# Expert slots in blocks of 256 tokens in place of tiles of 128

### Which function is being tuned?

```
gate_logits = einsum('bpd,de->bpe', x, W_gate)
top_w, top_idx = top_k(gate_logits, 2);  top_w = softmax(top_w)
for e in range(8):
    h = gelu(x @ W_in[e] + b_in[e])          # 256 -> 1024
    y = h @ W_out[e] + b_out[e]              # 1024 -> 256
    out = out + combine[..., e, None] * y
```

### What does the change do?

Slots are laid out in blocks of 256 in place of tiles of 128. An expert's slots begin at a multiple of 256, and 23 blocks (16 full ones and 7 left over) hold every case; that is room for 46 tiles. An up-product has 256 moving columns in place of 128 for one weight load. Each block has 48 down-products, 24 for each of its two halves. The hidden chunks lie in four PSUM banks (two chunks of 256 columns in each), used for every block, where before two tiles alternated in four banks. A turn of the loop has six blocks, so the table of offsets is read at four turn starts and once more behind the last, with eight registers each time. Two pieces of the later weights are split per block. The halves of the hidden layer lie in the room of `xT`, which nothing reads in this stage.

```diff
-GROUPS, PER_GROUP = 2, HC // 2
+GROUPS, PER_GROUP = 4, HC // 4
-SLOT_TILES = CHOICES * ALL_TILES + EXPERTS - 1
-TURN = 4
+WIDE = 2 * P
+BLOCKS_OF_SLOTS = CHOICES * B * SEQ // WIDE + EXPERTS - 1
+SLOT_TILES = 2 * BLOCKS_OF_SLOTS
+TURN = 6
...
-        hb = [ctx.enter_context(nc.psum_tensor(f"e_h{n}", [P, SEQ], F32)) for n in range(2 * GROUPS)]
+        hb = [ctx.enter_context(nc.psum_tensor(f"e_h{n}", [P, PER_GROUP, WIDE], F32)) for n in range(GROUPS)]
...
-                for c in range(KD):
-                    last = pe.transpose(tb[half][:, c * P:(c + 1) * P], xt[:, n, c * P:(c + 1) * P], k["ident"][:, :])
+                for s in range(2):
+                    pe.wait_ge(x_loaded[2 * half + s].sem, (j - half) * 8 + 16)
+                    for c in range(KD):
+                        last = pe.transpose(tb[half][:, c * WIDE + s * P:c * WIDE + (s + 1) * P], xt[:, 2 * half + s, c * P:(c + 1) * P],
+                                            k["ident"][:, :])
...
-                                last = pe.matmul(hb[half * GROUPS + g][:, n * P:(n + 1) * P], weights(ws, base + (c * HID + hc * P), P),
-                                                 xs[:, half, c * P:(c + 1) * P], start=first, stop=(ws == 1 and c == KD - 1))
+                                last = pe.matmul(hb[g][:, n, :], weights(ws, base + (c * HID + hc * P), P),
+                                                 xs[:, half, c, :], start=first, stop=(ws == 1 and c == KD - 1))
...
-                for hc in range(HC):
-                    for hs, ws in ((hh, 0), (hl, 0), (hh, 1)):
-                        last = pe.matmul(yb[half][:, 0:D], hs[:, half, hc * P:(hc + 1) * P], weights(ws, base + (W_IN + hc * D), D),
-                                         start=(hc == 0 and hs is hh and ws == 0), stop=(hc == HC - 1 and ws == 1))
+                for s in range(2):
+                    for hc in range(HC):
+                        for hs, ws in ((hh, 0), (hl, 0), (hh, 1)):
+                            last = pe.matmul(yb[half][:, s * D:(s + 1) * D], hs[:, half, hc, s * P:(s + 1) * P],
+                                             weights(ws, base + (W_IN + hc * D), D),
+                                             start=(hc == 0 and hs is hh and ws == 0), stop=(hc == HC - 1 and ws == 1))
```

More of the change, by code:

```diff
@@ L1323 @@
 CHOICES = 2
-GROUPS, PER_GROUP = 2, HC // 2
+GROUPS, PER_GROUP = 4, HC // 4
 ALL_TILES = B * TILES
-SLOT_TILES = CHOICES * ALL_TILES + EXPERTS - 1
-LAST = SLOT_TILES - 1
-TURN = 4
-TURNS = -(-SLOT_TILES // TURN)
-LAST_TURN = SLOT_TILES - (TURNS - 1) * TURN
+WIDE = 2 * P
+BLOCKS_OF_SLOTS = CHOICES * B * SEQ // WIDE + EXPERTS - 1
+SLOT_TILES = 2 * BLOCKS_OF_SLOTS
+LAST = BLOCKS_OF_SLOTS - 1
+TURN = 6
+TURNS = -(-BLOCKS_OF_SLOTS // TURN)
+LAST_TURN = BLOCKS_OF_SLOTS - (TURNS - 1) * TURN
 LAG = 2
@@ L1425, in _ @@
                       allow_small_or_imprecise_dtypes=True).then_inc(consts, 1)
-            pool.iota(threshold[:, :], pattern=[[P, ALL_TILES]], base=0, channel_multiplier=0,
+            pool.iota(threshold[:, :], pattern=[[WIDE, ALL_TILES]], base=0, channel_multiplier=0,
                       allow_small_or_imprecise_dtypes=True).then_inc(consts, 1)
@@ L1504, in _ @@
             chain.link(dve.tensor_reduce(base[:, :], above[:, 0, :, :], AX.X, ALU.add))
-            chain.do(dve.tensor_scalar(base_slot[:, :], base[:, :], float(P), None, ALU.mult))
+            chain.do(dve.tensor_scalar(base_slot[:, :], base[:, :], float(WIDE), None, ALU.mult))
             chain.link(dve.tensor_tensor(end[:, :], base[:, :], tiles_of[:, :], ALU.add))
@@ L1565, in experts @@
         xt = sb("xt", [P, X_BUFFERS, D])
[L1566 to L1571, removed]
-        hb = [ctx.enter_context(nc.psum_tensor(f"e_h{n}", [P, SEQ], F32)) for n in range(2 * GROUPS)]
+        xh = sb("xh", [P, 2, KD, WIDE], F16)
+        xl = sb("xl", [P, 2, KD, WIDE], F16)
+        hf = sb("hf", [P, HC, WIDE])
+        home = k["xT"][:, :, :].rearrange("p c t -> p (c t)").bitcast(F16).rearrange("p (a h t) -> p a h t", h=HC, t=WIDE)
+        hh, hl = home[:, 0:2, :, :], home[:, 2:4, :, :]
+        y = sb("y", [P, 2, 2, D])
+        hb = [ctx.enter_context(nc.psum_tensor(f"e_h{n}", [P, PER_GROUP, WIDE], F32)) for n in range(GROUPS)]
         yb = [ctx.enter_context(nc.psum_tensor(f"e_y{n}", [P, SEQ], F32)) for n in range(2)]
@@ L1623, in gather @@
                 if j >= X_BUFFERS:
-                    pool.wait_ge(x_low.sem, x_low.at(j - X_BUFFERS, 1) + 2)
+                    pool.wait_ge(x_low.sem, x_low.at(j // 2 - 2, 1) + 2)
                 pool.indirect_dma_start(xt[:, j % X_BUFFERS, :], None, x_rows,
@@ L1638, in _ @@
                 gather(j)
[L1639 to L1642, removed]
+            for j in range(2, BLOCKS_OF_SLOTS):
+                for s in range(2):
+                    gather(2 * j + s)
+                for n in range(2 * (j - 3), 2 * (j - 2)):
+                    if 0 <= n < PIECES:
+                        split_piece(n, n % 2)
         @block.tensor
@@ L1647, in weights, with turn_x @@
                 return m["w"][:, bass.ds(at + half * W_ALL, size)]
-            def turn_x(j, half, n):
+            def turn_x(j, half):
                 pe.wait_ge(x_low.sem, x_low.at(j, 1))
-                pe.wait_ge(x_loaded[n].sem, (j - n) * (16 // X_BUFFERS) + 16)
-                for c in range(KD):
-                    last = pe.transpose(tb[half][:, c * P:(c + 1) * P], xt[:, n, c * P:(c + 1) * P], k["ident"][:, :])
+                for s in range(2):
[3 more added lines that the diff above has]
+                                            k["ident"][:, :])
                 last.then_inc(x_turned.sem, 1)
@@ L1672, in down @@
                 pe.wait_ge(y_kept.sem, y_kept.at(j, 1))
-                pe.wait_ge(h_low.sem, h_low.at(j, 2 * GROUPS + GROUPS))
-                for hc in range(HC):
-                    for hs, ws in ((hh, 0), (hl, 0), (hh, 1)):
-                        last = pe.matmul(yb[half][:, 0:D], hs[:, half, hc * P:(hc + 1) * P], weights(ws, base + (W_IN + hc * D), D),
-                                         start=(hc == 0 and hs is hh and ws == 0), stop=(hc == HC - 1 and ws == 1))
+                pe.wait_ge(h_low.sem, h_low.at(j, GROUPS + GROUPS))
+                for s in range(2):
+                    for hc in range(HC):
[3 more added lines that the diff above has]
+                                             start=(hc == 0 and hs is hh and ws == 0), stop=(hc == HC - 1 and ws == 1))
                 last.then_inc(y_done.sem, 1)
@@ L1686, in turn @@
                     if not last or n < LAST_TURN - 1:
-                        turn_x(q * TURN + (n + 1), 1 - n % 2, (n + 1) % X_BUFFERS)
+                        turn_x(q * TURN + (n + 1), 1 - n % 2)
                     up(j, n % 2, bases[n + LAG])
             at = [pe.alloc_register(f"e_weights_at{n}") for n in range(TURN + LAG)]
-            turn_x(0, 0, 0)
+            turn_x(0, 0)
             turn(0, first=True)
@@ L1697, in _ @@
             for n in range(LAG):
-                j = SLOT_TILES - LAG + n
+                j = BLOCKS_OF_SLOTS - LAG + n
                 down(j, j % 2, bases[LAST_TURN + n])
@@ L1702, in _ @@
         def _(act):
-            act.sem_inc(gelu_done.sem, 2 * GROUPS)
+            act.sem_inc(gelu_done.sem, GROUPS)
             for half in range(2):
@@ L1709, in x_first @@
                 act.wait_ge(x_turned.sem, x_turned.at(j, 1))
-                act.copy(xh[:, half, :], tb[half][:, 0:D]).then_inc(x_high.sem, 1)
+                act.copy(xh[:, half, :, :].rearrange("p c t -> p (c t)"), tb[half][:, :]).then_inc(x_high.sem, 1)
             def gelu(j, half, e_at):
@@ L1717, in gelu @@
                         hc = g * PER_GROUP + n
-                        last = act.activation(hf[:, half, hc * P:(hc + 1) * P], hb[half * GROUPS + g][:, n * P:(n + 1) * P], ACT.Gelu,
+                        last = act.activation(hf[:, hc, :], hb[g][:, n, :], ACT.Gelu,
                                               bias=b_in[:, bass.ds(e_at + hc, 1)])
@@ L1723, in store_y @@
                 act.wait_ge(y_kept.sem, y_kept.at(j, 3))
-                act.dma_start(y_slots[bass.ds(j * P, P), :], y[:, half, :]).then_inc(y_stored[half].sem, 16)
+                rows = y_slots[bass.ds(j * WIDE, WIDE), :].rearrange("(s p) d -> p s d", p=P)
+                act.dma_start(rows, y[:, half, :, :]).then_inc(y_stored[half].sem, 16)
             def turn(q, first=False, last=False):
@@ L1743, in _ @@
             for half in range(2):
-                act.wait_ge(y_stored[half].sem, y_stored[half].at((SLOT_TILES - half + 1) // 2, 16))
+                act.wait_ge(y_stored[half].sem, y_stored[half].at((BLOCKS_OF_SLOTS - half + 1) // 2, 16))
         @block.vector
@@ L1748, in _ @@
             dve.sem_inc(x_low.sem, 2)
-            dve.sem_inc(h_low.sem, 2 * GROUPS)
+            dve.sem_inc(h_low.sem, GROUPS)
             dve.sem_inc(y_kept.sem, 2)
@@ L1759, in x_rest @@
```

(21 more changed lines are left out.)

### What did one profiled run look like?

The page is one execution under the profiler, slowest core; times in us unless marked ns, Lnnn a source line. Parts: engine busy times, 40 slices in busy tenths (PEclk is TensorE's granted clock), DMA queues, the critical chain, the costliest instruction groups (busy, mean ns, idle before and its releaser), DMA issues. The chain is left out here.

```text
span 1748.5 us, 27935 instructions
## 1 busy us (share of the span) xinstructions
PE 1449.6 (83%) x9456; PEld 845.8 (48%) x9485; DVE 884.0 (51%) x2018; ACT 548.7 (31%) x1103; POOL 323.4 (18%) x278
## 2 busy tenths in 40 slices
PE   7679999598873499999944659989899969899997
PEld 4346565355543478787723531333333324444544
DVE  3544451354435545444477459666565143636453
ACT  1023336111123233333322220645464622222221
POOL 0020000062217244444075210000000010101000
PEclk9879989788985699999956775998899989999999
DMA  6975310331206244444042056140400040000000
GB/s 156 196 170 80 109 44 2 124 124 51 69 12 204 73 136 135 135 135 124 25 154 62 24 97 92 74 49 13 61 1 1 1 197 1 12 0 12 0 12 12
DMA packets 73794, 130.22 MB, mean 74 GB/s; under 512 B 8723, under 2 KB 53644, under 8 KB 72428
## 3 DMA queue, kind: packets, MB, share of 16 engines
q1 hardware_dynamic: 64556, 114.58, 25.2%
q0 software_dynamic: 3408, 9.31, 2.4%
q10 hardware_dynamic: 5744, 5.18, 0.9%
HBM read 93.93 MB, written 34.73 MB: 74 GB/s over the span
## 5 line engine op out<-in xcount | busy, mean ns | idle before, releaser
L2474 DVE CUSTOM_DVE_ANT_0 c_masked<-c_bank,c_masks 128x512 f32<-128x512 f32 x256 | 165.5, 689 | 70.9 <-PE c_bank L2350 70.1
L2450 ACT ACTIVATE c_probs<-c_score 128x512 f32<-128x512 f32 x256 | 145.6, 602 | 106.0 <-PE c_score L2379 99.3
L1665 PE MATMUL e_h<-e_xh,m_w 128*128 128x128 f16 x1248 | 147.0, 225 | 0.1
L1676 PE MATMUL e_y<-m_w,e_hh 128*128 x624 | 113.5, 281 | 17.2 <-issue 14.8
L1665 PE MATMUL e_h<-e_xl,m_w 128*128 128x128 f16 x624 | 126.5, 221 | 0.0
L1665 PEld LDWEIGHTS e_h<-e_xh,m_w 128*128 x1248 | 112.5, 97 | 20.7 <-issue 1.1
L2350 PE MATMUL c_bank<-c_ks,c_qs 65*128 65x512 f16 x256 | 112.9, 447 | 7.6 <-PEq L48 5.6
L2667 DVE CAST f_high<-f_hf 128x512 bf16<-128x512 f32 x96 | 44.5, 463 | 144.7 <-ACT f_hf L2648 143.6
L804 DVE TENSOR_REDUCE a_mx<-a_max 128x4 f16<-128x512 f32 (+2 forms) x192 | 79.4, 464 | 72.9 <-PE a_max L590 72.1
L1718 ACT ACTIVATE e_hf<-e_h,e_b_in 128x128 f32<-128x128 f32 x312 | 88.8, 368 | 83.5 <-PE e_h L1665 83.5
L2378 PE MATMUL c_score<-c_masks,ident 128*128 128x512 f16 x256 | 100.9, 394 | 7.7 <-DMA c_ks<-k_parts 7.0
(11 more groups left out here) (379 smaller groups left out, 2782.6 us busy)
## 6 DMA issues: line engine op xcount, KB each, us to landing
e_raw<-in_ffn_w SPq DMA_DIRECT2D x32, 352.0 KB, 4.1
m_w<-in_moe_w SPq DMA_DIRECT2D x16, 512.0 KB, 5.5
g_raw<-in_moe_w SPq DMA_DIRECT2D x16, 512.0 KB, 4.3
ffn_high<-e_raw_high SPq DMA_DIRECT2D x32, 176.0 KB, 1.8
ffn_low<-e_raw_low SPq DMA_DIRECT2D x32, 176.0 KB, 1.9
f_wl<-ffn_low SPq DMA_DIRECT2D x1, 5632.0 KB, 22.1
y_slots<-e_y ACTq DMA_DIRECT2D x39, 128.0 KB, 3.8
a_ks<-k_parts SPq DMA_DIRECT2D x16, 256.0 KB, 11.3
```

The costliest lines, as they stand in the source:

```text
L1665: last = pe.matmul(hb[half * GROUPS + g][:, n * P:(n + 1) * P], weights(ws, base + (c * HID + hc * P), P), xs[:, half, c * P:(c + 1) * P], ...
L1676: last = pe.matmul(yb[half][:, 0:D], hs[:, half, hc * P:(hc + 1) * P], weights(ws, base + (W_IN + hc * D), D), start=(hc == 0 and hs is hh ...
L2450: act.activation(probs[:, n % 2, h, :], score[p % SCORE_BANKS][:, :], ACT.Exp).then_inc(exp_done.sem, 1)
L2474: dve.tensor_tensor_reduce(masked[:, u % 2, :], banks[u % MAX_BANKS][:, :], mask_q[:, t, :], 1.0, MASKED, ALU.add, ALU.max, mx[:, t, h:h + ...
```

### How long did it take before?

| | before |
|---|---|
| time, median of 3 runs | 1748.85 us (1746.7 to 1751.07) |
| time of the profiled execution | 1750.27 us |
| its span | 1748.5 us |
| TensorE products, busy | 1449.6 us (83%) |
| TensorE weight loads, busy | 845.8 us (48%) |
| VectorE, busy | 884.0 us (51%) |
| ScalarE, busy | 548.7 us (31%) |
| GpSimd, busy | 323.4 us (18%) |
| up-products (line 1665), records | 1872 |
| down-products (line 1676), records | 936 |

### Did it help?

The edit saved 0.83% of the run time.

The changed kernel takes 1735.27 us (median of 4 runs, 1733.9 to 1736.06), the kernel before 1749.96 us beside it (4 runs, 1746.7 to 1752.11). The ratio is 0.9917, with a 95% interval of 0.9899 to 0.9935: faster by some 15 us.

The account below looks back on a forecast made before the run. TensorE was taken to bound the experts' stretch. Up-products 11 us less, down-products 18 more, transposes 1.5 more, turn starts 18 less, fill and drain 2 more: together 8 us less, 1741 us, between 1728 and 1756 us.

Parts of the forecast that it names:

- Weight loads are hidden, products cost their columns: Experts' up-products: in a turn's first tile they start 55 ns apart, half a down-product's 110 ns, so loads cost nothing.
- Down-products 18 us more, transposes 1.5 us more: Experts' stage, padding to 46 tiles' worth from 39: down-products 39 x 2.63 to 23 x 5.26 us; transposes 0.22 to 0.44.
- Up-products 11 us less: Experts' stage: TensorE's sequencer feeding hides behind 110 ns at 256 columns; 39 x about 3.5 us become 23 x 5.5.
- Turn starts 18 us less: Experts' loop: ten starts cost 28 us with gaps and lowered clock; four cost 11 at most, less if work is queued.
- A longer fill and drain, 2 us: Experts' stage: filling and draining with blocks of 256 takes longer, adding about 2 us.
- Nothing outside the stage changes: Stages around the experts: left unsaid; the forecast sum has no term for them.
- The forecast's rival: Experts' stage: longer gaps or a block's longer chain add 5 to 10 us of waits, giving 1760 us; chance of slower 0.18.

### Why was the prediction right, and where its sum was wrong?

The forecast of 1741 us, 8 us less than before, with a range of 1728 to 1756 us, holds the measured 1735.27 us, and the direction is right. That the number came so near is in part luck, since the sum had two errors that cancel in part. The stage of the experts gave 28 us (mean of two traces) in place of 8, and the stages around it, whose change was not in the sum at all, took half of that back. With the rest unchanged the kernel would have come to some 1722 us, below the range.

**The main cause.** TensorE's sequencer, which computes the addresses of the weights, set the pace of the narrow up-products, and at the start of each turn of the loop it let TensorE run dry. For every 128 slots it computed 32 weight addresses for them, at some 46 ns each; now it does so for 256. The experiment that shows it left the blocks of 256 and cut each up-product into two of 128 columns. Where the second half of a block used the addresses of the first, 96 products took 5.36 us (56 ns each); with nothing changed but a second set of 32 addresses they took 7.39 us (77 ns), and the stage grew from 263.0 to 313.4 us. At 110 ns a wide product the sequencer gets 2.0 us ahead, so that the table load at a turn start, 1.18 us as before, is hidden: the idle time at turn starts fell from 17.1 us in ten to 0.4 us in four.

Point by point:

- *Weight loads are hidden, products cost their columns.* Right. With two narrow products and two loads in place of one wide product and one load, the block's up-products took only 0.1 us more, so one load per 256 slots is next to nothing of the gain. (Of the 50 records read as 2.74 us two are transposes; the 48 up-products start 56 ns apart.)
- *Down-products 18 us more, transposes 1.5 us more, for the room of 46 tiles in place of 39.* Right: 1104 x 109.4 ns are 120.8 us, 936 were 102.4 us, and the transposes take 0.43 us a block as forecast.
- *Up-products 11 us less, because the sequencer's feeding hides behind 256 columns.* The mechanism was right, the size was not. What is left of the stage when pauses, down-products, transposes and the lower clock are taken off went from 146.5 us (279.7 - 17.1 - 102.4 - 8.6 - 5.1) to 121.9 us (253.0 - 0.4 - 120.8 - 9.9): 25 us less. The term took 5.5 us for a block's up-products where 5.25 were measured, and 3.5 us for a tile's with the step to the down-products where it was 3.75. (As written, 39 x 3.5 and 23 x 5.5 are 10 us apart.) The 3.5 is about the mean of one turn whose first tile went at 55 ns a product, and such a tile is not the rule. In two traces of the kernel before, the first tile of a turn took 2.62 to 2.66 us from first to last start behind seven turn starts only, the seven where the down-products just ahead of it had taken 4.12 to 4.30 us at a lower clock in place of 2.63; behind the others it took 3.64 to 3.88 us. Slowed down-products let the sequencer get ahead for one tile, which fits the main cause.
- *Turn starts 18 us less: ten at 2.8 us against four that cost 11 at most, or less with work queued.* Mis-sized, since the work that was queued covered them all but wholly: 16.7 us of idle time went, and with it an estimated 5.1 us at the lower clock (behind three of the ten starts, not behind every second, the clock was 0.62 to 0.63 for 4.5 to 4.6 us, which is 1.7 us lost in each), 22 us together. That the table is read fewer times is not the reason: with six turns in place of four the changed kernel took 1734.86 us, the same. With tiles of 128 and five turns in place of ten it took 1766.13 us, 18 us more than with ten and 11 of them in the stage; there the longer loop's instructions appear to be fetched anew in every turn, and a jump back takes 5 to 6 us from the last address to the table load.
- *A longer fill and drain, 2 us.* Not found in the stage, which is 23 blocks of 10.93 us and 1.6 us besides.
- *Nothing outside the stage changes.* This was not said, but the sum rested on it, and it is the step that failed. In two traces each, all the rest took 1468.8 and 1461.8 us before and 1478.0 and 1480.1 us after. So the balance is about -28 us in the stage (280.2 to 252.6 us, means of two) and +14 us outside, for the 15 us that were measured. From the masked attention to the end the kernel before took 698.2 us twice and the changed one 712.1 and 705.8 us. TensorE was given a lower clock there (0.59 and 0.76 against 0.80 twice in the same 35 us of work), which by estimate explains at most 10 of the 14 us and 4 of the 8. The blocks of 256 as such are not the reason: with tiles of 128 and eight in a turn this part took 704.2 us, and with blocks of 256 and up-products cut in two 701.2 and 700.9 us. Why the later stages, whose work is the same, differ from kernel to kernel is open.

The forecast's rival, in which longer gaps or a block's longer chain make TensorE wait, is refuted for this kernel: TensorE was busy for all of the 10.93 us of a block, and idle for 0.4 us in the whole stage.

### What carries over to other kernels?

Where a loop takes its addresses from registers, count the address computations per product, not the weight loads: 32 for 48 narrow products held them at some 75 ns where 56 were to be had. Wider products, or an order in which neighbours share an address, both free the sequencer. Once it is 2 us ahead, reading a table of eight offsets at a turn start costs next to nothing here. A loop that has grown too long is another matter: with shared addresses and two narrow products the sequencer was 1.2 us ahead, and the jump back still cost 4.76 us. A gain in one stage must be checked against the stages behind it: here half of it was not seen in the total.

### What did the runs show of the hardware that was not expected?

A loop's jump back can cost far more than the table read behind it. With 784 products, weight loads and address computations in a turn (4 tiles of 74 + 74 + 48) the sequencer needed 0.6 us from the last address of the turn to the table load; with 1488 (6 blocks of 100 + 100 + 48) 0.6 to 0.7 us; with 1568 (8 tiles) 5.8 and 5.2 us, and 8.7 us of idle time in the second case, where the load itself took 3.16 us. With 2064 (6 blocks of two narrow products) it was 5.0 us, and with 2256 (the same with addresses of their own) 4.4 us.

The traces show instructions being fetched in the long loops and not in the short ones. On DMA queue 8, of kind "instruction", no packet moves from 640 to 848 us in the kernel before, nor in the second pass of the changed kernel's loop (712 to 787 us); with eight tiles of 128 in a turn 26 packets of 16 KB move from 640 to 848 us, and with two narrow products in blocks of 256 ten from 712 to 787 us. The view does not name the queue's engine; that the packets are TensorE's is concluded from their coming and going with its loop. The Trainium skill, page "Runtime: NRT & Kernel Launch", section "Instruction fetch mechanics", says that a taken branch to code outside the two pages that are held fetches it before it goes on, and gives TensorE's instruction memory as 2048 instructions. The traces agree that fetching goes with the slow jumps. But the step lies between 1488 and 1568 by this count, below 2048; the count leaves out the waits, the loads of the table and the branch.

In the changed stage the granted clock was 1.00, the full 2.4 GHz, in every window of 20 us from 600 to 840 us. In the kernel before, behind three of the ten turn starts, after a pause of some 2 us, TensorE ran at 1.2 GHz for a while (a granted clock of 0.62 to 0.63 over 4.5 to 4.6 us); in a second trace of the same kernel the down-products were slowed behind four.
